# Token mixer, slice stage: the constant row of the slice logits added by a bf16 matmul of three parts onto PSUM; maximum and subtraction read PSUM

## The chip, the cores and the metric

One NeuronCore of a Trainium2 chip runs the whole program in one launch. The metric is the device time of that launch in microseconds (us), the median of several runs.

## What is computed

Eight blocks run one after the other on x (2048 tokens by 128 features), each on the layer norm of x and added to x: three graph attention layers, a neighbour average, two mixtures of experts, a state space block, and last the block of this change, a token mixer over 8 heads of 64 slices. Its first half, cut to what matters:

```python
xm = (x @ W_x.T + b_x).reshape(B, N, H, P).transpose(0, 2, 1, 3)
temp = jnp.maximum(temperature, 1e-06)
sw = jax.nn.softmax((xm @ W_slice.T + b_slice) / temp, axis=-1)     # 2048 tokens, 8 heads, 64 slices
snorm = sw.sum(2)
st = jnp.einsum('bhnc,bhng->bhgc', fx, sw) / (snorm + 1e-05)[..., None]
```

For one token the logits of all heads are one row of 512 numbers: the normed token times a 128 x 512 matrix, plus a row of 512 constants that is the same for every token (b_x @ W_slice.T + b_slice, divided by temp). Each head's 64 logits go through a softmax. The weights sw, summed against the tokens, give 64 slices per head, which a second state space block works on; sw then spreads its result back over the tokens.

## The kernel before, in words

Every engine runs its own straight program, written out by hand, and the engines meet at semaphores. The eight stages follow one another (`STAGES`, L51); the change lies in the last one, `slice`.

**Setup of the stage.** `slice_weights_tensor` (L1543) puts the product of the two weight matrices into PSUM bank 0 and the constant row, the same on all 128 partitions, into bank 1. `slice_vector` (L1743) divides both by the temperature (L1750 to L1755) into `logit_w` and `logit_c`, then clears five buffers (L1758 to L1762). `logit_w` and `logit_c` lie in the memory of `adjT`, and most of the loop's buffers lie in `big`, so the trace names them so. TensorE (`slice_tensor`, L1565) waits for `s_logit_w`, makes the logits of tiles 0 and 1, and runs 26 matmuls on zeros (`warm`, L1591), which compute nothing.

**The loop.** The 2048 tokens are 16 tiles of 128. The loop is a hardware loop of three turns of four tiles and a fourth turn written out (`slice_groups`, L1559); GpSimd's has four turns. Two buffers alternate for each step, and `on_tile(eng, g, name, k)` (L1512) waits until step `name` is done for tile k. Tile i goes through:

- TensorE L1572: logits of tile i (f32, 128 x 512) into PSUM bank i % 2. It waits until tile i - 2 has left that bank (`s_add`).
- VectorE, `centred`: L1770 adds `logit_c` to the bank, into `s_logit` in SBUF; L1773 takes the maximum of each head; L1776 subtracts it, `s_logit` from and to SBUF.
- ScalarE L1670: exp.
- VectorE L1786 and L1790: sum of each head and its reciprocal.
- GpSimd L1734: weights sw = exp times reciprocal; L1738: sw added to the running sum `s_acc`.
- TensorE L1581: sw against the tokens into bank 2; L1585: four transposes of sw into bank 3 or 4.
- ScalarE L1692: copy of the transposes to `sw_T`; L1678 and L1679: copies of the operands of tile i + 4.

What sets the order around the change is the way the tiles are interleaved, on TensorE and on VectorE:

```python
for i in range(4):                    # TensorE, slice_tensor
    logits(g, i + 2)                  # L1578
    on_tile(pe, g, "s_sw", i)         # then L1581 and L1585 of tile i
for i in range(4):                    # VectorE, slice_vector
    centred(g, i + 1)                 # L1783
    on_tile(dve, g, "s_exped", i)     # then L1786 and L1790 of tile i
```

**After the loop.** TensorE sums `s_acc` over the partitions (L1594) when GpSimd has added tile 15; what follows is a chain of small steps that all hang on it.

Of the kernel before, what the change touches and what calls it, by code (L numbers as in the profile page):

```python
# [18 lines left out]
BF16 = mybir.dt.bfloat16  # L19
F32R = mybir.dt.float32r  # L20
I32 = mybir.dt.int32
ALU = mybir.AluOpType
ACT = mybir.ActivationFunctionType
AX = mybir.AxisListType

P = 128
# [22 lines left out]
SI = 512  # L49
# [4 lines left out]
def program(nc, t, outs):  # L54
    with ExitStack() as ctx:
        def sb(name, shape, dt=F32):
            return ctx.enter_context(nc.sbuf_tensor(name, shape, dt))
# [9 lines left out]
        def later(name, count):  # L67
            return reused[name][1] + count

        def S(name):  # L70
            name = reused.get(name, (name,))[0]
            if name not in sems:
                sems[name] = ctx.enter_context(nc.semaphore(name))
            return sems[name]
# [5 lines left out]
        ps = ctx.enter_context(nc.psum_tensor("ps", [P, 8, 512], F32))  # L80
# [119 lines left out]
        def in_adj(n, rows=P):  # L200
            a_o[0] += n
            assert a_o[0] <= NT * N // 2
            return adj_words[0:rows, a_o[0] - n:a_o[0]]
# [18 lines left out]
        logit_w = in_adj(SI)  # L222
        logit_c = in_adj(SI)
# [18 lines left out]
        s_logit = big[:, o5:o5 + 1024].rearrange("p (b n) -> p b n", b=2)  # L242
        s_exp = big[:, o5 + 1024:o5 + 2048].rearrange("p (b n) -> p b n", b=2)
        s_sw = big[:, o5 + 2048:o5 + 3072].rearrange("p (b n) -> p b n", b=2)
        s_acc = big[:, o5 + 3072:o5 + 3584]
        s_hT = big[:, o5 + 3584:o5 + 4096].rearrange("p (i n) -> p i n", n=P)
# [4 lines left out]
        s_max = sb("s_max", [P, 2, SH])  # L251
        s_sum = sb("s_sum", [P, 2, SH])
        s_rec = sb("s_rec", [P, 2, SH])
        before = sb("before", [SG, SG])
        low = sb("low", [SG, SG])

        block = ctx.enter_context(nc.Block())

# [1253 lines left out]
        def on_tile(eng, g, name, k):  # L1512

            eng.wait_ge(S(name), g * 4 + (k + 1 + 2))
# [14 lines left out]
        def after_mamba(name, count):  # L1529
            return reused[name][1] + count  # L1530

        TILES = ["s_logits", "s_add", "s_maxed", "s_sub", "s_exped", "s_summed", "s_rec", "s_sw", "s_acc", "s_A",
                 "s_turned", "s_swT", "s_stagedT", "s_staged"]
        S_LOADED = 16 * 15
        HPARTS = [(0, P), (1, P), (2, P), (3, P), (4, NS), (5, NS)]
# [1 line left out]
        def heads8(ap, rows, w):  # L1537
            return ap.unsqueeze(2).to_broadcast([rows, SH, w])

        def by_head(ap):  # L1540
            return ap.rearrange("p (h g) -> p h g", h=SH)
# [22 lines left out]

        def slice_tensor(pe, n):  # L1565
            pe.wait_ge(S("s_logit_w"), 2)
            pe.wait_ge(S("s_cleared"), 1)

            def logits(g, i):
                on_tile(pe, g, "s_stagedT", i)  # L1570
                on_tile(pe, g, "s_add", i - 2)
                pe.matmul(ps[:, i % 2, :], s_hT[:, i % 4, :], logit_w, start=True, stop=True)\  # L1572
                    .then_inc(S("s_logits"), 1)

            def body(g, last):
                for i in range(4):
                    if not (last and i >= 2):
                        logits(g, i + 2)  # L1578
                    on_tile(pe, g, "s_sw", i)
                    on_tile(pe, g, "s_staged", i)  # L1580
                    pe.matmul(ps[:, 2, :], s_h[:, i, :], s_sw[:, i % 2, :], start=False, stop=False,  # L1581
                              skip_group_check=True).then_inc(S("s_A"), 1)
                    on_tile(pe, g, "s_swT", i - 2)
                    for k in range(4):
                        mm = pe.transpose(ps[:, 3 + i % 2, k * P:(k + 1) * P], s_sw[:, i % 2, k * P:(k + 1) * P],  # L1585
                                          ident[:, :])
                    mm.then_inc(S("s_turned"), 1)

            logits(0, 0)
            logits(0, 1)  # L1590
            warm(pe, 3, 26)  # L1591
            slice_groups(pe, body)
# [4 lines left out]
            for k in range(4):  # L1597
                mm = pe.matmul(ps[:, 6, k * P:(k + 1) * P], wfx_T[:, k * P:(k + 1) * P], A_T[:, k * P:(k + 1) * P],
                               start=True, stop=True)
# [5 lines left out]
            for k in range(4):  # L1605
                mm = pe.matmul(ps[0:SG, 1, 0:2 * SH], st_T[:, k, :], hy_in[:, k, SI * 2 + 2 * NS:HYP],
                               start=(k == 0), stop=(k == 3))
            mm.then_inc(S("y_dt_in"), 1)
            for q, w in HPARTS:
                c0 = SI + q * P if q < 4 else 2 * SI + (q - 4) * NS  # L1610
                for k in range(4):
                    mm = pe.matmul(ps[0:w, 3, q * SG:(q + 1) * SG], hy_in[:, k, c0:c0 + w], st_T[:, k, :],
                                   start=(k == 0), stop=(k == 3))
# [32 lines left out]
            for c in range(4):  # L1646
                for k in range(4):
                    mm = pe.matmul(ps[:, 3, c * SG:(c + 1) * SG], hy_out[:, k, c * P:(c + 1) * P], yg_T[:, k, :],
                                   start=(k == 0), stop=(k == 3))
# [8 lines left out]
            for c in range(NG):  # L1658
                for i in range(4):
                    at = (4 * c + i) * P  # L1660
                    for k in range(4):
                        mm = pe.matmul(ps[:, 4 + c, i * P:(i + 1) * P], sw_T[:, k, at:at + P], slice_w[:, k, :],  # L1662
                                       start=(k == 0), stop=(k == 3))
# [79 lines left out]
        def slice_vector(dve, n):  # L1743
            dve.wait_ge(S("logits_loaded"), later("logits_loaded", 16 * 5))
            dve.tensor_scalar(temp_b, temp_b, 1e-6, None, ALU.max).then_inc(S("s_temp"), 1)
            dve.wait_ge(S("s_temp"), later("s_temp", 1))
            dve.reciprocal(temp_b, temp_b).then_inc(S("s_temp"), 1)
            dve.wait_ge(S("s_weights"), later("s_weights", 1))
# [6 lines left out]
            dve.tensor_tensor(by_head(logit_c), by_head(logit_c), heads8(temp_b, P, SG), ALU.mult)\  # L1755
                .then_inc(S("s_logit_w"), 1)

            dve.memset(s_acc, 0.0).then_inc(S("s_zeroed"), 1)  # L1758
            dve.memset(ones[:, :], 1.0).then_inc(S("s_zeroed"), 1)
            dve.memset(block_o[:, :, :], 0.0).then_inc(S("y_block"), 1)  # L1760
# [5 lines left out]
            def centred(g, i):  # L1766
                b = i % 2
                on_tile(dve, g, "s_logits", i)
                on_tile(dve, g, "s_exped", i - 2)
                dve.tensor_tensor(s_logit[:, b, :], ps[:, b, :], logit_c, ALU.add).then_inc(S("s_add"), 1)  # L1770
                on_tile(dve, g, "s_add", i)
                on_tile(dve, g, "s_sub", i - 2)
                dve.tensor_reduce(s_max[:, b, :], by_head(s_logit[:, b, :]), AX.X, ALU.max)\  # L1773
                    .then_inc(S("s_maxed"), 1)
                on_tile(dve, g, "s_maxed", i)
                dve.tensor_tensor(by_head(s_logit[:, b, :]), by_head(s_logit[:, b, :]),  # L1776
                                  heads8(s_max[:, b, :], P, SG), ALU.subtract).then_inc(S("s_sub"), 1)

            def body(g, last):
                for i in range(4):  # L1780
                    b = i % 2
                    if not (last and i == 3):
                        centred(g, i + 1)  # L1783
                    on_tile(dve, g, "s_exped", i)
                    on_tile(dve, g, "s_rec", i - 2)
                    dve.tensor_reduce(s_sum[:, b, :], by_head(s_exp[:, b, :]), AX.X, ALU.add)\  # L1786
                        .then_inc(S("s_summed"), 1)
                    on_tile(dve, g, "s_summed", i)
                    on_tile(dve, g, "s_sw", i - 2)
                    dve.reciprocal(s_rec[:, b, :], s_sum[:, b, :]).then_inc(S("s_rec"), 1)  # L1790

            centred(0, 0)
            slice_groups(dve, body)
            dve.wait_ge(S("s_loaded"), later("s_loaded", S_LOADED))
# [148 lines left out]
        CREDITS |= {name: 2 for name in CHUNKS}  # L1943
        CREDITS |= {name: 2 for name in TILES}

# [59 lines left out]
        @block.vector  # L2005
        def _(dve):
            for s in STAGES:
                if s[:3] == "gnn":
                    gat_vector(dve, "L" + s[3], NORMS[s])
                if s[:3] == "moe":  # L2010
                    moe_vector(dve, "L" + s[3], NORMS[s])
                if s == "mamba":
                    mamba_vector(dve, NORMS[s])
                if s == "slice":
                    slice_vector(dve, NORMS[s])
                if s == "sage":
                    sage_vector(dve, NORMS[s])
# [15 lines left out]
        @block.tensor  # L2033
        def _(pe):
            gat_setup_tensor(pe)
            for s in STAGES:
                if s == "slice":
                    slice_weights_tensor(pe, need[s])
                if s[:3] == "gnn":
                    gat_tensor(pe, "L" + s[3], NORMS[s])  # L2040
                if s[:3] == "moe":
                    moe_tensor(pe, "L" + s[3], NORMS[s])
                if s == "mamba":
                    mamba_tensor(pe, NORMS[s])
                if s == "slice":
                    slice_tensor(pe, NORMS[s])
                if s == "sage":
                    sage_tensor(pe, NORMS[s])
# [72 lines left out]
```

## Time and profile before

| | |
|---|---|
| median of 3 runs | 1016.23 us (1015.99 to 1017.48) |
| the profiled execution | 1017.77 us, its span 1016.0 us |
| busy over the span | PE 927.3, DVE 786.5, ACT 605.4, POOL 221.9 us |
| mean granted clock of TensorE | 0.956 |
| the chain that ended last, by engine | PE 63%, DVE 21%, issue 8%, ACT 4%, DMA 2%, POOL 1% |
| busy from 900 to 920 us (slice loop) | PE 12.78, DVE 17.95, ACT 7.55, POOL 13.37 of 20 us |
| busy from 920 to 940 us (slice loop) | PE 13.61, DVE 18.24, ACT 7.77, POOL 12.93 of 20 us |

PE is TensorE, DVE VectorE, ACT ScalarE, POOL GpSimd. The last two rows are the stretch of the change: it runs from about 892 to 956 us. A busy share says how much an engine worked, not whether its work was waited for; for that one reads the order of the instructions in time.

### The profile page before, as it was taken

What the parts mean: (1) busy time and instruction counts of PE and PEld (TensorE: products, weight loads), DVE (VectorE), ACT (ScalarE), POOL (GpSimd) and SP (SyncE); (2) the same over time, 40 slices, a digit from 0 to 9 for tenths busy, and PEclk for the clock granted to TensorE, in tenths of its full rate; (3) what the DMA queues carried; (4) which work ended last, traced back from release to release, by engine and by line L of the source; (5) the groups of instructions that cost most, each with busy time, mean ns of one, the idle gap of its engine ahead of it and who ended that gap; (6) DMA issues with size and microseconds to landing.
All of it is one profiled execution on the core that took longest, in us unless ns stands there. A gap on an engine that the chain in (4) does not pass through costs nothing.

```text
span 1016.0 us, 16830 instructions
## 1 busy us (share of the span) xinstructions
PE 927.3 (91%) x5679; PEld 741.4 (73%) x5679; DVE 786.5 (77%) x1620; ACT 605.4 (60%) x1126; POOL 221.9 (22%) x192
## 2 busy tenths in 40 slices
PE   6999999989988889887999999999989999976798
PEld 5998777669975545556667878787779999932467
DVE  4897799848978886873457999999748999688751
ACT  5795688857735444423024888888677787524230
POOL 2001366000013475542200122220000000036600
PEclk9998999999999997878999999999989999989989
DMA  9920322100000000001002111120000000030001
GB/s 198 212 45 2 109 104 103 42 1 1 2 1 1 1 1 1 1 5 38 1 1 68 63 62 62 67 98 13 1 1 1 2 2 2 15 148 0 1 1 42
DMA packets 29410, 38.54 MB, mean 38 GB/s; under 512 B 4672, under 2 KB 25808, under 8 KB 27280
## 3 DMA queue, kind: packets, MB, share of 16 engines
q1 hardware_dynamic: 21024, 29.28, 8.8%
q0 software_dynamic: 8320, 8.39, 5.0%
q8 instruction: 40, 0.66, 0.3%
q14 instruction: 26, 0.21, 0.1%
HBM read 44.87 MB, written 1.18 MB: 45 GB/s over the span
## 4 chain that ended last, share of the span: by engine, by line
PE 63%; DVE 21%; issue 8%; ACT 4%; DMA 2%; POOL 1%; DVEq 0%; ACTq 0%; SPq 0%; POOLq 0%
PE ps L448 22%; PE ps L702 14%; DVE h_parts L861 5%; PE ps L1418 4%; DVE big L871 4%; PE ps L318 3%; DVE big L1270 2%; DMA adjT<-in_adjT 2%; PE ps L1662 1%; PE ps L1061 1%; PE ps L422 1%; PE ps L326 1%; PE ps L990 1%; DVE stats L272 1%; PE ps L763 1%
## 5 line engine op out<-in xcount | busy, mean ns | idle before, releaser
L448 PE MATMUL ps<-G,big 128*128 128x129 f32 x2048 | 234.5, 275 | 1.3 <-DVE big L574 1.1
L448 PEld LDWEIGHTS ps<-G,big 128*128 128x128 f32 x2048 | 231.1, 192 | 2.5 <-DVE big L574 2.5
L574 DVE SCALAR_TENSOR_TENSOR big<-big,F,adjT 128x512 f32<-128x512 f32 x256 | 184.2, 747 | 29.6 <-PE ps L448 6.9
L702 PE MATMUL ps<-h_parts,w_parts 128*128 128x512 f32 x576 | 163.4, 393 | 7.3 <-DVE h_parts L861 7.1
L510 ACT ACTIVATE big<-ps,KF 128x512 f32<-128x512 f32 x256 | 157.6, 704 | 18.4 <-DVE big L574 14.1
L702 PE MATMUL ps<-hT_parts,w_parts 128*128 128x512 f32 x576 | 164.0, 395 | 0.5 <-PE ps L745 0.5
L871 DVE TENSOR_TENSOR big<-big 128x512 f32<-128x512 f32 x192 | 142.0, 743 | 10.0 <-ACT big L790 7.9
L861 DVE TENSOR_TENSOR h_parts<-big,h_parts 128x512 fp32r<-128x512 f32 x192 | 144.9, 756 | 1.1
L783 ACT CAST h_parts<-big 128x512 fp32r<-128x512 f32 x192 | 118.5, 617 | 37.9 <-DVE big L871 37.8
L790 ACT ACTIVATE big<-ps,b_T 128x512 f32<-128x512 f32 x192 | 130.9, 686 | 15.8 <-PE ps L702 14.9
L702 PEld LDWEIGHTS ps<-h_parts,w_parts 128*128 128x128 f32 x576 | 106.6, 188 | 37.8 <-issue 8.5
L702 PEld LDWEIGHTS ps<-hT_parts,w_parts 128*128 128x128 f32 x576 | 109.3, 191 | 26.4 <-ACT big L790 2.3
L897 POOL CAST w_parts<-expert_in 128x256 fp32r<-128x256 f32 (+1 forms) x32 | 45.7, 1429 | 295.1 <-PE ps L702 211.7
L318 PE MATMUL ps<-zeros 128*128 128x256 bf16 x682 | 84.0, 282 | 4.9 <-DVE x L1466 4.2
L318 PEld LDWEIGHTS ps<-zeros 128*128 128x128 bf16 x682 | 68.5, 102 | 18.6 <-DVE x L1466 4.6
L1734 POOL TENSOR_TENSOR big<-big,s_rec 128x512 f32<-128x512 f32 x16 | 16.7, 1041 | 228.5 <-DVE s_rec L1790 228.5
L311 ACT ACTIVATE big<-x,shift,rstd 128x128 f32<-128x128 f32 x64 | 28.1, 486 | 32.6 <-DVE shift L300 32.6
L1270 DVE SCALAR_TENSOR_TENSOR big<-big,conv_w 128x512 f32<-128x512 f32 (+1 forms) x48 | 39.3, 824 | 8.7 <-ACT big L1106 8.3
L1418 PE MATMUL ps<-big,adjT 128*128 128x385 bf16 x256 | 43.3, 327 | 0.0
L899 POOL TENSOR_TENSOR w_parts<-expert_in,w_parts 128x256 fp32r<-128x256 f32 (+1 forms) x32 | 40.3, 1258 | 2.6
L331 ACT COPY hT<-ps 128x512 f32<-128x512 f32 x32 | 18.5, 580 | 33.7 <-PE ps L326 33.5
L1418 PEld LDWEIGHTS ps<-big,adjT 128*128 128x128 bf16 x256 | 25.0, 98 | 16.6
(300 smaller groups left out, 1194.3 us busy)
## 6 DMA issues: line engine op xcount, KB each, us to landing
big<-comb_L SPq DMA_DIRECT2D x14, 1024.0 KB, 5.0
adjT<-in_adjT POOLq DMA_DIRECT2D x8, 1024.0 KB, 31.4
expert_in<-in_L_ffn_W SPq DMA_DIRECT2D x16, 256.0 KB, 5.0
adjT<-in_L_hyinT SPq DMA_DIRECT2D x1, 2336.0 KB, 10.0
expert_in<-in_L_ffn_W SPq DMA_DIRECT2D x16, 128.0 KB, 4.4
x<-in_x SPq DMA_DIRECT2D x4, 256.0 KB, 4.5
adjT<-in_L_hyoutT SPq DMA_DIRECT2D x1, 1024.0 KB, 5.0
out<-x SPq DMA_DIRECT2D x4, 256.0 KB, 2.3
```

What stands on the lines that cost most here:

```text
L318: pe.matmul(ps[:, bank, 0:256], zeros[:, 0:P], zeros[:, 0:256], start=True, stop=True)
L448: mm = pe.matmul(ps[:, b0 + i // 2, i % 2 * VC:(i % 2 + 1) * VC], PR[:, j % SLOTS, i * P:(i + 1) * P], G[:, sign, j, :], start=(j == 0 and ...
L510: act.activation(scaled[:, j % AHEAD, :], ps[:, 6 + k % 2, :], ACT.Identity, bias=0.0, scale=KF[:, sign, j:j + 1]).then_inc(S("scaled"), 1)
L574: dve.scalar_tensor_tensor(PR[:, j % SLOTS, :], scaled[:, j % AHEAD, :], F[:, sign, j:j + 1], adjT[:, j, c * 512:(c + 1) * 512], ALU.min i ...
L702: mm = pe.matmul(out, w[p], xs[q], start=flags["first"] and step == 0, stop=flags["first"] and step == 2, skip_group_check=not flags["first"])
L783: act.copy(h_parts[:, 0, i % RING, :], act_h[:, i % RING, :]).then_inc(S("h_hi"), 1)
L790: act.activation(act_h[:, i % RING, :], ps[:, 4 + i % RING, :], ACT.Gelu if L == "L0" else ACT.Relu, bias=b1_T[L][:, bass.ds(jj * (2 * HC[ ...
L861: dve.tensor_tensor(h_parts[:, 1, i % RING, :], act_h[:, i % RING, :], h_parts[:, 0, i % RING, :], ALU.subtract).then_inc(S("h_lo"), 1)
L871: dve.tensor_tensor(act_h[:, i % RING, :], act_h[:, i % RING, :], comb_b[:, s, c * 512:(c + 1) * 512], ALU.mult).then_inc(S("prod"), 1)
L897: pool.tensor_copy(w_parts[:, s, w, 0, 0:H], raw).then_inc(S("w_hi"), 1)
L1270: dve.scalar_tensor_tensor(conv[0:w, q, :], conv_raw[0:w, q, k:k + 512], conv_w[0:w, q, k:k + 1], conv[0:w, q, :], ALU.mult, ALU.add).then ...
L1418: mm = pe.matmul(ps[:, b, 0:PW], adjT[:, j, i * P:(i + 1) * P], sage_y[:, j, 0:PW], start=(j == 0), stop=(j == NT - 1))
```

## The change

Each token's constant row is now added by TensorE. A matmul whose 128 x 128 stationary operand is all ones adds, to every row of the output, the sum of the moving operand's 128 rows. The moving operand `c_parts` is zero but for rows 0, 32 and 64, which hold three bf16 parts of the constant row: its rounded value, the rounded rest, and the rest of that. The result of the f32 matmul stays open (`stop=False`) and the bf16 matmul closes it. The adding instruction on VectorE (old L1770) is gone, the maximum and the subtraction read the PSUM bank, and the bank is free again after the subtraction (`s_sub`) in place of the addition.

```diff
-        TILES = ["s_logits", "s_add", "s_maxed", "s_sub", "s_exped", "s_summed", "s_rec", "s_sw", "s_acc", "s_A",
+        TILES = ["s_logits", "s_maxed", "s_sub", "s_exped", "s_summed", "s_rec", "s_sw", "s_acc", "s_A",
...
         def slice_tensor(pe, n):
             pe.wait_ge(S("s_logit_w"), 2)
+            pe.wait_ge(S("s_c_parts"), 5)
             pe.wait_ge(S("s_cleared"), 1)
 
             def logits(g, i):
                 on_tile(pe, g, "s_stagedT", i)
-                on_tile(pe, g, "s_add", i - 2)
-                pe.matmul(ps[:, i % 2, :], s_hT[:, i % 4, :], logit_w, start=True, stop=True)\
+                on_tile(pe, g, "s_sub", i - 2)
+                pe.matmul(ps[:, i % 2, :], s_hT[:, i % 4, :], logit_w, start=True, stop=False)
+                pe.matmul(ps[:, i % 2, :], ones_bf[:, :], c_parts[:, :], start=False, stop=True)\
                     .then_inc(S("s_logits"), 1)
...
             dve.tensor_scalar(temp_b, temp_b, 1e-6, None, ALU.max).then_inc(S("s_temp"), 1)
+            dve.memset(ones_bf[:, :], 1.0).then_inc(S("s_c_parts"), 1)
+            dve.memset(c_parts[:, :], 0.0).then_inc(S("s_c_parts"), 1)
+            dve.wait_ge(S("s_c_parts"), 2)
...
+            dve.wait_ge(S("s_logit_w"), 2)
+            dve.tensor_copy(c_parts[0:1, :], logit_c[0:1, :]).then_inc(S("s_c_parts"), 1)
+            dve.wait_ge(S("s_c_parts"), 3)
+            dve.tensor_tensor(c_rest[0:1, :], logit_c[0:1, :], c_parts[0:1, :], ALU.subtract).then_inc(S("s_c_rest"), 1)
+            dve.wait_ge(S("s_c_rest"), 1)
+            dve.tensor_copy(c_parts[32:33, :], c_rest[0:1, :]).then_inc(S("s_c_parts"), 1)
+            dve.wait_ge(S("s_c_parts"), 4)
+            dve.tensor_tensor(c_parts[64:65, :], c_rest[0:1, :], c_parts[32:33, :], ALU.subtract)\
+                .then_inc(S("s_c_parts"), 1)
...
                 on_tile(dve, g, "s_exped", i - 2)
-                dve.tensor_tensor(s_logit[:, b, :], ps[:, b, :], logit_c, ALU.add).then_inc(S("s_add"), 1)
-                on_tile(dve, g, "s_add", i)
                 on_tile(dve, g, "s_sub", i - 2)
-                dve.tensor_reduce(s_max[:, b, :], by_head(s_logit[:, b, :]), AX.X, ALU.max)\
-                    .then_inc(S("s_maxed"), 1)
+                dve.tensor_reduce(s_max[:, b, :], by_head(ps[:, b, :]), AX.X, ALU.max).then_inc(S("s_maxed"), 1)
                 on_tile(dve, g, "s_maxed", i)
-                dve.tensor_tensor(by_head(s_logit[:, b, :]), by_head(s_logit[:, b, :]),
+                dve.tensor_tensor(by_head(s_logit[:, b, :]), by_head(ps[:, b, :]),
                                   heads8(s_max[:, b, :], P, SG), ALU.subtract).then_inc(S("s_sub"), 1)
```

Three places show it in the order of the instructions. The first is VectorE in the middle of the loop, one tile of `centred`, then the sum and reciprocal of the tile before; before the change:

```order
L1514 REGISTER_ALU
L1770 TENSOR_TENSOR big<-ps,adjT 128x512
L1773 TENSOR_REDUCE s_max<-big 128x8
L1776 TENSOR_TENSOR big<-big,s_max 128x512
L1786 TENSOR_REDUCE s_sum<-big 128x8
L1790 RECIPROCAL s_rec<-s_sum 128x8
```

and with it:

```order
L1517 REGISTER_ALU
L1788 TENSOR_REDUCE s_max<-ps 128x8
L1790 TENSOR_TENSOR big<-ps,s_max 128x512
L1800 TENSOR_REDUCE s_sum<-big 128x8
L1804 RECIPROCAL s_rec<-s_sum 128x8
```

One instruction of 128 x 512 is gone, and the two behind it read `ps`. The second place is TensorE in the loop, from the transposes of one tile to those of the next; before:

```order
L1585 MATMUL ps<-ident,big 128x128 x4
L1514 REGISTER_ALU
L1572 MATMUL ps<-adjT,big 128x512
L1581 MATMUL ps<-big 128x512
L1585 MATMUL ps<-ident,big 128x128 x4
```

and now:

```order
L1517 REGISTER_ALU
L1576 MATMUL ps<-adjT,big 128x512
L1577 MATMUL ps<-c_parts,ones_bf 128x512
L1586 MATMUL ps<-big 128x512
L1590 MATMUL ps<-ident,big 128x128 x4
```

The bf16 matmul (L1577) stands between the logits and the matmul that waits for GpSimd. The third place is VectorE in the setup of the stage, with the change:

```order
L1750 TENSOR_SCALAR expert_in<-expert_in 128x8
L1751 MEMSET ones_bf 128x128
L1752 MEMSET c_parts 128x256
L1755 RECIPROCAL expert_in<-expert_in 128x8
L1758 TENSOR_TENSOR adjT<-ps,expert_in 128x512
L1760 TENSOR_TENSOR adjT<-ps,expert_in 128x512
L1763 TENSOR_TENSOR adjT<-adjT,expert_in 128x512
L1767 CAST c_parts<-adjT 1x512
L1769 TENSOR_TENSOR c_rest<-adjT,c_parts 1x512
L1771 CAST c_parts<-c_rest 1x512
L1773 TENSOR_TENSOR c_parts<-c_rest,c_parts 1x512
L1775 MEMSET big 128x512
```

Two memsets come in ahead of the wait for the weights, and four instructions on one partition between `logit_c` (L1763) and the memsets; TensorE's first logits wait for the fourth.

## Rows read from the trace of the kernel before

**Rows 1.** Groups by line, VectorE, whole span: busy us, mean ns; idle before, releaser.
```profile
L1776 DVE TENSOR_TENSOR big<-big,s_max 128x512 f32<-128x512 f32 x16 | 17.6, 1100 | 0.6
L1770 DVE TENSOR_TENSOR big<-ps,adjT 128x512 f32<-128x512 f32 x16 | 11.0, 689 | 4.2 <-PE ps L1572 3.4 <-issue 0.7
...
L1492 DVE TENSOR_REDUCE sage_sum<-ps 128x128 f32<-128x384 f32 x16 | 8.6, 538 | 0.0
...
L366 DVE COPY value_w<-gat_pack 128x512 f32<-128x512 f32 x1 | 0.7, 735 | 0.0
```

**Rows 2.** One line, L1776: duration in ns, minimum, median, maximum.
```profile
L1776 DVE TENSOR_TENSOR big<-big,s_max x16: 691/1048/1604, 896.1 to 949.8; 128x512 f32<-128x512 f32 x16
```

**Rows 3.** Timeline of one period of the loop: start us, duration us, engine, line.
```profile
903.55 0.20 DVE L1790 RECIPROCAL s_rec<-s_sum 128x8 f32<-128x8 f32 x1
...
903.72 0.69 DVE L1770 TENSOR_TENSOR big<-ps,adjT 128x512 f32<-128x512 f32 x1
903.84 1.04 POOL L1734 TENSOR_TENSOR big<-big,s_rec 128x512 f32<-128x512 f32 x1 [1.46 <-DVE s_rec L1790]
...
904.93 1.12 PE L1581 MATMUL ps<-big 128*128 128x512 f32 x2 [1.51 <-POOL big L1734]
904.96 1.26 POOL L1738 TENSOR_TENSOR big<-big 128x512 f32<-128x512 f32 x1
905.17 1.60 DVE L1776 TENSOR_TENSOR big<-big,s_max 128x512 f32<-128x512 f32 x1
...
905.90 0.60 PE L1585 MATMUL ps<-ident,big 128*128 128x128 f32 x4
...
906.33 1.02 PE L1572 MATMUL ps<-adjT,big 128*128 128x512 f32 x2
...
906.69 0.67 DVE L1786 TENSOR_REDUCE s_sum<-big 128x8 f32<-128x512 f32 x1
...
907.40 0.20 DVE L1790 RECIPROCAL s_rec<-s_sum 128x8 f32<-128x8 f32 x1
907.50 0.63 ACT L1670 ACTIVATE big<-big 128x512 f32<-128x512 f32 x1
907.57 0.69 DVE L1770 TENSOR_TENSOR big<-ps,adjT 128x512 f32<-128x512 f32 x1
```

**Rows 4.** Timeline, VectorE ahead of GpSimd's first instruction.
```profile
898.15 0.69 DVE L1776 TENSOR_TENSOR big<-big,s_max 128x512 f32<-128x512 f32 x1
898.76 0.68 DVE L1786 TENSOR_REDUCE s_sum<-big 128x8 f32<-128x512 f32 x1
```

**Rows 5.** Timeline of the stage's start, VectorE and TensorE.
```profile
890.30 0.69 DVE L1750 TENSOR_TENSOR adjT<-ps,expert_in 128x512 f32<-128x512 f32 x1 [4.28 <-PE ps L1551]
...
892.37 3.78 PE L1572 MATMUL ps<-adjT,big 128*128 128x512 f32 x4 [1.57 <-DVE adjT L1755]
...
894.65 0.69 DVE L1770 TENSOR_TENSOR big<-ps,adjT 128x512 f32<-128x512 f32 x1 [0.16 <-PE ps L1572]
...
895.95 3.44 PE L318 MATMUL ps<-zeros 128*128 128x256 bf16 x26
...
899.22 1.02 PE L1572 MATMUL ps<-adjT,big 128*128 128x512 f32 x2
...
900.28 0.69 DVE L1770 TENSOR_TENSOR big<-ps,adjT 128x512 f32<-128x512 f32 x1 [0.61 <-PE ps L1572]
```

**Rows 6.** Windows, TensorE: stretch, length, busy, granted clock, DMA share, GB/s.
```profile
890.00:892.00 2.00, 0.80 (x4) 0.50 0.98 406
...
896.00:897.00 1.00, 1.00 (x7) 0.59 0.87 374
```

**Rows 7.** The page's groups: TensorE's bf16 matmuls of 385 columns.
```profile
L1418 PE MATMUL ps<-big,adjT 128*128 128x385 bf16 x256 | 43.3, 327 | 0.0
```

**Rows 8.** Timeline of the loop's end: weights of tile 14, and the sum over partitions.
```profile
951.56 1.04 POOL L1734 TENSOR_TENSOR big<-big,s_rec 128x512 f32<-128x512 f32 x1 [1.46 <-DVE s_rec L1790]
...
956.40 1.06 PE L1594 MATMUL ps<-big,ones 128*128 128x512 f32 x2
```

More of the change, by code:

```diff
@@ L255, in program @@
         low = sb("low", [SG, SG])
+        ones_bf = sb("ones_bf", [P, P], BF16)
+        c_rest = sb("c_rest", [P, SI])
+        c_parts = sb("c_parts", [P, SI], BF16)
         block = ctx.enter_context(nc.Block())
```

## The prediction

> **What bounds the kernel now.** I read the busy table and the windows first: in the slice loop VectorE is busy some 18 of 20 us, everything else 14 or less, so VectorE is the engine to look at. The groups by line [rows 1] then show one line out of step: the subtraction L1776 takes 1100 ns in the mean, while the addition L1770, of the same size, takes 689. Its single durations run from 691 to 1604 ns [rows 2], so it is not slow by itself; something holds it. The timeline tells what [rows 3]: GpSimd's L1738 runs from 904.96 to 906.22, the subtraction starts at 905.17 inside it and ends at 906.77, which is 0.55 us after GpSimd has finished. Ahead of GpSimd's first instruction the same subtraction takes 0.69 and lets the sum start 0.61 after it [rows 4]. So a subtraction with both inputs in SBUF stands still while GpSimd's add runs. The addition L1770 reads one input from PSUM and one from SBUF, runs from 903.72 under GpSimd's L1734 of 903.84 [rows 3], and in none of its 16 times is it stretched (mean 689) [rows 1].
>
> One tile costs VectorE what lies between two reciprocals: 907.40 - 903.55 = 3.85 us [rows 3]. It is 0.17 from reciprocal to addition, 1.45 for addition and maximum together (903.72 to 905.17, 0.72 each), 1.52 for the held subtraction (905.17 to 906.69) and 0.71 for the sum. VectorE has no gap there: it is the bound, and no other engine is.
>
> **What it removes.** The addition, 0.72 per tile. And the hold: the subtraction now reads PSUM and one SBUF tensor, as L1770 does, so I price it at its free pitch, 0.61 [rows 4]. VectorE's tile becomes 0.72 + 0.61 + 0.71 + 0.17 = 2.21 us in place of 3.85. Were VectorE still the bound, 16 tiles would give back 26 us. They will not, because of what is late next.
>
> Reading PSUM is priced as reading SBUF: L1770, with PSUM, has 689 ns and the free L1776, with SBUF alone, 691 [rows 1, 2]; a maximum over PSUM is nearest to L1492, 538 ns for 384 elements [rows 1], which for 512 is 717 at most (538 x 512/384), and less by whatever part of it is fixed; I leave its pitch at 0.72. The Trainium skill speaks against the change here: "VectorE: DVE Perf Modes", section on the TRN2 errata, gives a VectorE instruction from PSUM a fixed cost of 120 cycles against 58 from SBUF, 65 ns more; by it, an estimate, two such instructions add 0.13 us to a period of two tiles, about 0.9 us in all, and the result would be 1011.8 in place of 1010.9. The pair 689 and 691 does not bear the rule out, and the sum goes by the pair.
>
> **What is late next.** The tiles are interleaved so that a circle forms. GpSimd makes the weights of tile k; TensorE, in its order, then does L1581 and L1585 of tile k and the logits of tile k + 3; VectorE, in its order, must take maximum and subtraction of tile k + 3 before the sum and reciprocal of tile k + 2; and GpSimd's weights of k + 2 wait for those. So two tiles cannot pass faster than once round. From the starts in [rows 3]: weights 903.84 to L1581 904.93, 1.09; to the transposes 905.90, 0.97; to the logits 906.33, 0.43. From logits to VectorE's start, where VectorE was waiting for them: 899.22 to 900.28, 1.06 [rows 5]. Then the new bf16 matmul. Its 512 columns are priced from 256 matmuls of 385 columns with 43.3 us of busy time [rows 7]: 0.169 each, times 512/385, is 0.22 us. Then maximum 0.72, subtraction 0.61, sum 0.71, reciprocal to GpSimd 0.29 (903.55 to 903.84). The circle: 1.09 + 0.97 + 0.43 + 1.06 + 0.22 + 0.72 + 0.61 + 0.71 + 0.29 = 6.10 us for two tiles, 3.05 per tile. It beats VectorE's own 2.21 and TensorE's (0.97 + 0.43 + 1.06 + 0.22 = 2.68), so **the bound moves from VectorE to this circle**. ScalarE keeps clear of it: exp stands 3.66 us behind the weights and ends at 4.29 (907.50 + 0.63 - 903.84) [rows 3], while the circle asks for it at 5.10. GpSimd's two instructions, 1.04 and 1.26, fit too.
>
> The bf16 matmul's price is bounded by 0.22, nothing but its columns, and 0.43, were it run at half clock as in the setup. Below 0.22 nothing can be had, its columns have to pass. I take 0.22, since TensorE runs at full clock in the loop.
>
> **The setup.** The two memsets lie in VectorE's wait of 4.28 us for TensorE [rows 5] and cost nothing; they are a few tenths long, so that cover is not at risk. The four instructions on one partition lie in the open: TensorE's first logits, at 892.37 [rows 5], now wait for them. Nearest rows: the copy L366, 735 ns, and a subtraction, 691 [rows 1, 2]; at 0.72 each 2.9 us. An instruction on one partition has no row here; a half of that, if casts run faster, is the lower end, 735 and a little the upper. TensorE starts the logits at 895.3. Its granted clock is 0.50 there, 1.2 GHz, and rises to 2.4 only near 896.8 (0.59 in the mean of the stretch 896 to 897), 4.4 us after it resumed work [rows 6]; I let it rise 4 to 5 us after 895.3, so the first two logits are slow as before (3.78 us), and their two bf16 matmuls take 0.45 each: until 899.9 or 900.0. The 26 matmuls on zeros took 3.27 (895.95 to 899.22) and take about 3.1. The logits of tile 2 start at 903.1, not 899.22: **the setup loses 3.9 us**. VectorE's five memsets are 2.9 later as well, but end ahead of the logits and are hidden.
>
> **The sum.** Logits of tile 2 at 903.1; TensorE is through them at about 904.3 and does tile 0, whose weights are ready; logits of tile 3 follow 1.40 later (904.93 to 906.33 in [rows 3]), at 905.7. VectorE takes tile 3 at 905.7 + 1.28 = 907.0; weights of tile 2 follow 0.72 + 0.61 + 0.71 + 0.29 later, at 909.3. Six circles to tile 14: 909.3 + 6 x 6.10 = 945.9. For the turns of the hardware loop, which show as issue time (0.7 us on L1770 [rows 1]) and of which only GpSimd's three lie on the circle, I add 0.4: 946.3. Before, it was 951.56 [rows 8]. What follows, 4.84 us until L1594 and the whole chain behind it, is bound by GpSimd, TensorE and the chain, and moves as it stands. Gain: 951.56 - 946.3 = 5.3 us: about 9 in the loop against 3.9 in the setup.
>
> The profiled execution took 1017.77 with a span of 1016.0, 1.5 above the median of the runs; it would take 1012.5, and the median 1016.23 - 5.3 = **1010.9 us**.
>
> **The rivals.**
>
> 1. *The hold stays.* If the subtraction waits for GpSimd although it reads PSUM (it still reads s_max from SBUF), its pitch is 1.52, not 0.61, and each circle 7.01. Six and one first passage, 7 x 0.91 = 6.4 us, eat the gain: 1017.3. For it speaks only that s_max is in SBUF; against it L1770, which had the same mix of inputs. 5 in 100.
> 2. *The bf16 matmul costs more than its columns.* If weights of another type are not loaded under the f32 passes, or the clock is late by a few us in the setup, each circle grows by 0.1 to 0.4 or the setup by 1 to 3: 1012 to 1014. Against it: each matmul of [rows 7] has a weight load of its own, and they pass in 0.169. 18 in 100. In the extreme the bf16 matmul stands alone like any logits, 1.06 in place of 0.22, and 7 x 0.84 = 5.9 us end at no change.
> 3. *TensorE stays at half clock (the slower side).* TensorE is now idle from 890.8, when its setup work ends, to 895.3, 4.5 us in place of 1.6, and the clock was already at 0.50 then [rows 6]. If the 26 matmuls on zeros do not bring it back, the loop, in which TensorE works two thirds of the time, runs at 1.2 GHz: the TensorE part of the circle (0.97 + 0.43 + 0.22 and some 0.9 of the logits) doubles, 2.5 us more per circle. The point of decision is two circles, 12 us at half clock; through six it is 15 us: 1026. Against it: before, 4.4 us of work were enough, and here 7.7 us are one block. 5 in 100.
> 4. *The setup costs less.* One-partition instructions at half the price and no loss at the loop's turns: 1009. 7 in 100.
>
> That the change would not do what it says is ruled out by the order of the instructions.
>
> **How the numbers follow.** The forecast has 65 in 100. About 0.2% (2.0 us) is what a measurement of this kernel can tell from no change. Faster by more than that, below 1014.2: the forecast, rival 4 and nearly all of rival 2, 0.88. Within: rival 1 and the extreme of rival 2, 0.07. Slower: rival 3, 0.05. The range takes rival 4 at one end and a circle with 0.2 more and a clock 1.5 late at the other: 1008.6 to 1013.9; what is left out is the end of rival 2, and rivals 1 and 3.
>
> **What would show it.** In the profile after: the subtraction at 0.69 in the minimum and the maximum; the maximum likewise; VectorE waiting for TensorE's L1577 in each tile, some 0.8 us; reciprocals 3.05 apart; logits of tile 2 near 903.1 and L1594 near 951.1, all else being equal. The prediction is wrong in its mechanism if the subtraction still reaches 1.6, if VectorE has no waits in the loop, or if the distance of reciprocals is not near 3.05; it is wrong in a size if only the setup is off.

## The result, and the profile after

| | before | after |
|---|---|---|
| median | 1016.11 us (4 runs, 1015.56 to 1017.48) | 1008.53 us (4 runs, 1006.57 to 1010.3) |
| ratio | | 0.9923, 95% interval 0.9909 to 0.9938 |
| the profiled execution | 1017.77 us, span 1016.0 | 1010.3 us, span 1008.5 |
| busy of VectorE | 786.5 us | 773.2 us |
| mean granted clock of TensorE | 0.956 | 0.959 |

The kernel became 7.6 us faster; 5.3 were forecast, and 1008.53 lies 0.07 under the range. In a second set of runs it had 1007.99 us (ratio 0.9904, interval 0.9884 to 0.9923). To read where the time went I use one mark in every profile, the start of the stage's first instruction on VectorE, the one on the temperature, called **the stage's start** here. It lies at 885.62 us before and 886.50 after: what comes earlier is the same program, and its own length differs by some us from execution to execution.

**The subtraction.** The groups by line, VectorE, from 880 to 1008 us, columns as in [rows 1], and below them the single durations of the subtraction as in [rows 2]:

```profile
L1790 DVE TENSOR_TENSOR big<-ps,s_max 128x512 f32<-128x512 f32 x16 | 11.1, 691 | 0.5
L1788 DVE TENSOR_REDUCE s_max<-ps 128x8 f32<-128x512 f32 x16 | 11.1, 691 | 14.0 <-PE ps L1577 9.5 <-remote 3.2 <-ACT big L1675 0.7
L1800 DVE TENSOR_REDUCE s_sum<-big 128x8 f32<-128x512 f32 x16 | 10.8, 675 | 0.7 <-ACT big L1675 0.7
```

```profile
L1790 DVE TENSOR_TENSOR big<-ps,s_max x16: 690/691/692, 898.9 to 945.3; 128x512 f32<-128x512 f32 x16
```

The mean of 1100 ns has become 691, with 2 ns between the shortest and the longest, where [rows 2] had 691 to 1604. The hold worked in both directions, which the prediction did not say. Where the subtraction began first, before the change, it was GpSimd's add that stretched (timeline, VectorE and GpSimd):

```profile
916.71 0.69 DVE L1776 TENSOR_TENSOR big<-big,s_max 128x512 f32<-128x512 f32 x1
916.73 1.81 POOL L1738 TENSOR_TENSOR big<-big 128x512 f32<-128x512 f32 x1 [0.16 <-POOL big L1734]
```

Its 16 durations were 1261 to 1809 ns before and are 1263 to 1276 after. And VectorE now waits 14.0 us ahead of its maximum, 9.5 of them for TensorE's bf16 matmul: it is no longer the bound.

**The loop.** The timeline of one circle after the change, answering to [rows 3]:

```profile
907.06 1.04 POOL L1739 TENSOR_TENSOR big<-big,s_rec 128x512 f32<-128x512 f32 x1 [1.78 <-DVE s_rec L1804]
...
908.16 1.12 PE L1586 MATMUL ps<-big 128*128 128x512 f32 x2 [1.09 <-POOL big L1739]
...
909.12 0.60 PE L1590 MATMUL ps<-ident,big 128*128 128x128 f32 x4
...
909.56 1.02 PE L1576 MATMUL ps<-adjT,big 128*128 128x512 f32 x2
...
910.84 0.69 DVE L1788 TENSOR_REDUCE s_max<-ps 128x8 f32<-128x512 f32 x1 [1.48 <-remote]
...
911.56 0.69 DVE L1790 TENSOR_TENSOR big<-ps,s_max 128x512 f32<-128x512 f32 x1
...
912.17 0.68 DVE L1800 TENSOR_REDUCE s_sum<-big 128x8 f32<-128x512 f32 x1
...
912.88 0.20 DVE L1804 RECIPROCAL s_rec<-s_sum 128x8 f32<-128x8 f32 x1
...
913.16 1.04 POOL L1739 TENSOR_TENSOR big<-big,s_rec 128x512 f32<-128x512 f32 x1 [1.34 <-DVE s_rec L1804]
```

From weights to the weights two tiles on, 913.16 - 907.06 = 6.10 us, piece by piece 1.10, 0.96, 0.44, 1.28, 0.72, 0.61, 0.71, 0.28: the circle as forecast. Over all six circles from tile 2 to tile 14 it is 37.5 us or 6.25 each: three take 6.09 or 6.10, and the three in which a turn of the hardware loop falls 6.24 to 6.56.

**The setup.** Timeline, VectorE and TensorE, answering to [rows 5]:

```profile
893.16 0.41 DVE L1767 CAST c_parts<-adjT 1x512 bf16<-1x512 f32 x1
893.61 0.68 DVE L1769 TENSOR_TENSOR c_rest<-adjT,c_parts 1x512 f32<-1x512 f32 x1
894.32 0.42 DVE L1771 CAST c_parts<-c_rest 1x512 bf16<-1x512 f32 x1
894.77 0.68 DVE L1773 TENSOR_TENSOR c_parts<-c_rest,c_parts 1x512 bf16<-1x512 f32 x1
...
895.55 2.04 PE L1576 MATMUL ps<-adjT,big 128*128 128x512 f32 x2 [3.98 <-DVE c_parts L1773]
...
903.46 1.02 PE L1576 MATMUL ps<-adjT,big 128*128 128x512 f32 x2
```

The logits of tile 2 come 16.96 us after the stage's start (903.46 - 886.50), against 13.60 before: the setup costs 3.4 us.

**Behind the loop.** The sum over partitions (L1594, now L1599) starts 65.3 us after the stage's start, against 70.8: 5.5 us earlier, setup and loop together, where 5.3 were forecast. But from that sum to the end the span is 59.6 us before and 56.7 after, and there nothing was changed. TensorE's 48 small matmuls show it, first before, then after (timeline, TensorE):

```profile
966.65 7.32 PE L1612 MATMUL ps<-adjT 128*128 128x64 f32 x48
```

```profile
962.01 4.86 PE L1617 MATMUL ps<-adjT 128*128 128x64 f32 x48
```

and the windows of 1 us say why, before (columns as in [rows 6]):

```profile
967.00:968.00 1.00, 1.00 (x11) 1.00 0.00 0
968.00:969.00 1.00, 1.00 (x9) 0.75 0.00 0
969.00:970.00 1.00, 1.00 (x7) 0.50 0.00 0
...
974.00:975.00 1.00, 1.00 (x2) 0.50 0.00 0
975.00:976.00 1.00, 1.00 (x3) 0.83 0.00 0
```

From 968.5 to 975.3 us TensorE had half its clock, 1.2 GHz. Just ahead it had been idle twice, 0.75 us at 961.6 and 0.6 us at 965.5. In the profile after the same instructions with the same two waits lie at 952 to 966 us, and every window there has 1.00.

So: 5.5 from the stage, 2.9 from the stretch behind it, less 0.9 by which this execution came later to the stage's start: 7.5, the difference of the spans of the two profiled executions.

### The profile page after: what moved, and what is told of

Same layout as the page of the kernel before. It is cut to its first block, busy times and chain, and to the rows that moved or that the text cites. A ratio compares the mean times of both kernels' runs of the same rounds, so it can differ in the third digit from the quotient of the medians.

```text
span 1008.5 us, 16835 instructions
## 1 busy us (share of the span) xinstructions
PE 926.5 (92%) x5691; PEld 741.9 (74%) x5695; DVE 773.2 (77%) x1610; ACT 605.7 (60%) x1126; POOL 221.0 (22%) x192
## 4 chain that ended last, share of the span: by engine, by line
PE 62%; DVE 23%; issue 8%; ACT 4%; POOL 1%; DMA 0%; DVEq 0%; another core or an unknown queue 0%; ACTq 0%; SPq 0%; POOLq 0%
PE ps L451 22%; PE ps L705 14%; DVE h_parts L864 5%; PE ps L1421 4%; DVE big L874 4%; PE ps L321 3%; DVE big L1273 3%; PE ps L384 1%; PE ps L425 1%; PE ps L1667 1%; PE ps L329 1%; DVE stats L275 1%; POOL big L1739 1%; PE ps L1064 1%; PE ps L993 1%
## 5 line engine op out<-in xcount | busy, mean ns | idle before, releaser
L793 ACT ACTIVATE big<-ps,b_T 128x512 f32<-128x512 f32 x192 | 131.0, 687 | 15.8 <-PE ps L705 14.9
L321 PE MATMUL ps<-zeros 128*128 128x256 bf16 x682 | 86.1, 286 | 4.9 <-DVE x L1469 4.2
```

What stands on the lines that cost most here:

```text
L321: pe.matmul(ps[:, bank, 0:256], zeros[:, 0:P], zeros[:, 0:256], start=True, stop=True)
L793: act.activation(act_h[:, i % RING, :], ps[:, 4 + i % RING, :], ACT.Gelu if L == "L0" else ACT.Relu, bias=b1_T[L][:, bass.ds(jj * (2 * HC[ ...
```

## The experiments

**Theory A**: in the loop a circle of weights, logits and softmax sets the pace, and the rest of the gain is TensorE's clock behind the loop. **B**: the pace is an engine's own work. **C**: the rest lies in the instructions of the tail. The table has, from each profile, the logits of tile 2 and the sum over partitions from the stage's start, the time from that sum to the end, and the medians.

| run | median us (runs) | ratio to before (95%) | logits of tile 2 | sum over partitions | behind it |
|---|---|---|---|---|---|
| before_again | 1017.66 (12) | 1.0009 (0.9993 to 1.0025) | 13.6 | 70.7 | 59.6 |
| again | 1007.99 (5) | 0.9904 (0.9884 to 0.9923) | 16.9 | 65.2 | 56.8 |
| e1_no_const | 1006.65 (5) | 0.9903 (0.9884 to 0.9921) | 13.6 | 60.4 | 59.6 |
| e2_sub_psum | 1009.14 (6) | 0.9921 (0.9901 to 0.9941) | 13.6 | 66.7 | 56.7 |
| e3_double | 1012.9 (8) | 0.9963 (0.9947 to 0.9979) | 17.4 | 67.2 | 59.6 |
| e4_fill_before | 1013.49 (12) | 0.9968 (0.9956 to 0.998) | 13.6 | 70.8 | 56.7 |
| e5_fill_after | 1007.64 (6) | 0.9922 (0.9901 to 0.9943) | 16.9 | 65.2 | 56.7 |
| e6_setup | 1007.34 (6) | 0.9921 (0.9898 to 0.9944) | 12.6 | 63.2 | 56.8 |
| e7_order | 1005.06 (4) | 0.9889 (0.9871 to 0.9908) | 12.7 | 60.1 | 59.6 |
| e8_all | 1000.69 (6) | 0.9859 (0.9833 to 0.9884) | 12.7 | 60.2 | 56.8 |
| e9_shift | 1013.21 (12) | 0.9973 (0.9955 to 0.999) | 16.9 | 67.1 | 59.5 |
| e10_memsets | 1002.8 (5) | 0.9875 (0.9851 to 0.9899) | 13.4 | 59.3 | 56.8 |

**Both kernels once more.** No edit.

> The changed kernel once more, to see how its time spreads and whether TensorE's half-clock stretch after the loop, there in the profile before (968.75 to 975.3 us) and absent in the one after, comes and goes. Theory A (circle of weights in the loop, and TensorE's clock after it): the loop repeats to a tenth, the sum over partitions again about 5.5 us earlier than before relative to the stage's start, and executions differ by 1 to 3 us with the half-clock stretches; 1007 to 1010. Theory C (the extra gain lies in the instructions themselves): the same tail in each execution, and no half-clock stretch there.

> The kernel before once more. Theory A2 (whether the tail has a half-clock stretch hangs on where it lies behind the stage's start, and repeats for one kernel): the stretch again, from about 12 us after the sum over partitions, the tail behind that sum 59.6 us, as in the first profile. Rival G (chance of each execution): it may be absent, the tail 56.7 us.

Measured: each lies in the stage to a tenth where it lay in its first profile, tail included, with the half-clock stretch in the kernel before and none in the changed one. Single executions still spread by 3 to 5 us (again 1004.9 to 1008.3, before_again 1013.4 to 1018.5) with the mean granted clock (1018.5 us at 0.956, 1013.4 at 0.963); so executions of one kernel are not all alike. The profiles show where a good part of that lies: ahead of the stage, where all these kernels run the same program, TensorE had half clock for 54.6 us in all, by the trace's clock records, in the profile with the earliest start of the stage (e8, 880.87) and for 75.1 in the one with the latest (e9, 887.36; in the first profile before it was 75.1 too, with the start at 885.62). A difference of 1 or 2 us between medians of 4 to 6 executions therefore says little here; the times counted from the stage's start say more. The tail is not chance alone, since both kernels showed theirs twice.

**The constant row left out.**

```diff
-                pe.matmul(ps[:, i % 2, :], s_hT[:, i % 4, :], logit_w, start=True, stop=False)
-                pe.matmul(ps[:, i % 2, :], ones_bf[:, :], c_parts[:, :], start=False, stop=True)\
+                pe.matmul(ps[:, i % 2, :], s_hT[:, i % 4, :], logit_w, start=True, stop=True)\
```

and without the memsets, casts and subtractions that prepare it.

> The changed kernel without the bf16 matmul and without the setup of its operands; it leaves out the constant row. Theory A: the circle is 0.22 shorter, seven passages 1.5 us, and the setup 3.4 us shorter, so 4.9 us less than the changed kernel, about 1003.6 us, reciprocals 2.9 to 3.0 us apart. Rival B (TensorE's own work sets the pace of the loop): 16 x 0.22 = 3.5 and 3.4, 6.9 us less, 1001.6.

Measured: the sum over partitions 4.85 us earlier than in the changed kernel (60.4 against 65.3), 4.9 expected; weights of tile 2 to tile 14 in 36.2 us against 37.5, so 0.21 per circle for the bf16 matmul. Rival B, which wanted 6.9, falls. But the median fell by 1.3 only: the tail took 59.6 us here. I had not expected that.

**The subtraction from PSUM alone.**

```diff
-                on_tile(pe, g, "s_add", i - 2)
+                on_tile(pe, g, "s_sub", i - 2)
...
-                dve.tensor_tensor(by_head(s_logit[:, b, :]), by_head(s_logit[:, b, :]),
+                dve.tensor_tensor(by_head(s_logit[:, b, :]), by_head(ps[:, b, :]),
```

> The kernel before with one part of the change alone: the subtraction reads PSUM, the addition and the maximum stay as they were; it leaves the constant row out of the subtraction's input. Theory A: no subtraction over 0.70 us, VectorE's tile 2.93 us, but the circle with the addition in it is 5.88 + 0.72 = 6.60, 3.30 per tile: about 4.8 us less than before, 1011.4. Rival B (VectorE's own work sets the pace): 2.93 per tile, about 9 us less, 1007. Rival D (the hold does not come from the two SBUF inputs): subtractions up to 1.6 us remain, 1016.

The subtraction's durations, in the source view of its line:

```profile
L1776 DVE TENSOR_TENSOR big<-ps,s_max x16: 691/692/692, 894.8 to 944.0; 128x512 f32<-128x512 f32 x16
```

The hold is gone, and all that was changed is where one input lies and, with it, which step frees the bank. The Trainium skill states this, in "SBUF — State Buffer", section on who interferes with whom: a VectorE instruction with two SBUF inputs and a GpSimd instruction that reads SBUF exclude each other; one with at most one such input does not wait (in instructions without a two-port mode, as this one). The trace agrees, with 691 to 692 ns here and 690 to 692 in the changed kernel. The loop did not fall to VectorE's own 2.93 us per tile but to 3.36 (weights of tile 2 to 14 in 40.35 us), near the circle's 3.30. Weights of tile 14 come 4.75 us earlier than before, where A said 4.8 and B 9; the sum over partitions only 4.1. The 0.6 between them is TensorE's clock: in this profile a half-clock stretch of 3.4 us lies at the loop's end, behind a wait of 2.25 us for GpSimd (timeline and windows, TensorE):

```profile
946.65 1.96 PE L1581 MATMUL ps<-big 128*128 128x512 f32 x2 [2.25 <-POOL big L1734]
```

```profile
946.00:947.00 1.00, 0.35 (x1) 0.90 0.00 0
947.00:948.00 1.00, 1.00 (x2) 0.50 0.00 0
```

The tail behind it was the short one, and the median fell by 7.3.

**Twice the bf16 matmul.**

```diff
+                pe.matmul(ps[:, i % 2, 0:256], zeros[:, 0:P], zeros[:, 0:256], start=False, stop=False)
+                pe.matmul(ps[:, i % 2, 256:512], zeros[:, 0:P], zeros[:, 0:256], start=False, stop=False)
                 pe.matmul(ps[:, i % 2, :], ones_bf[:, :], c_parts[:, :], start=False, stop=True)\
```

> The changed kernel with two more bf16 matmuls of 256 columns on zeros ahead of the one on the parts, so twice the columns. Theory A: each circle grows by 0.22 to 0.25, seven passages 1.5 to 1.8 us, the setup by 0.9 at half clock: 2.5 us more than the changed kernel, about 1011. Rival B (TensorE sets the pace): 3.5 in the loop, 4.4 in all. Rival E (weight loads between types stand in the open): 0.1 or more for each of the two, up to 4 us more.

Measured: the sum 2.0 us later than in the changed kernel, where A said 2.5, B 4.4 and E up to 4; weights of tile 2 to tile 14 in 38.6 us against 37.5, 0.19 per circle. So two more weight loads cost nothing that shows beyond the columns: rivals B and E fall, and so does the part of the prediction's rival 2 that rests on weight loads. The median rose by 4.9: 2.0, and 2.9 for a tail with the half-clock stretch, which this kernel has though its tail is the changed kernel's, instruction for instruction.

**The gaps behind the loop filled**, in the kernel before and in the changed one:

```diff
-            warm(pe, 6, 38)
+            warm(pe, 6, 45)
...
-            warm(pe, 1, 18)
+            warm(pe, 1, 23)
```

> The kernel before with its matmuls on zeros after the loop made more, 45 for 38 and 23 for 18, so that TensorE has no idle time of over 0.3 us between the loop's end and its 48 small matmuls. Theory A (the extra gain is TensorE's clock after the loop): the 48 matmuls take 4.8 us in place of 7.3, the half-clock stretch is gone, 2.4 us less than before, 1013.7. Theory C (it is not the clock): no change, 1016.1.

> The changed kernel with the same longer fills. Theory A: executions that fell into the half-clock stretch lose it, those that did not stay: the mean falls by 0 to 1.5 us and the spread becomes smaller, 1007.5. Theory C: no change.

The timeline of TensorE behind the loop, the kernel before with the fills:

```profile
952.39 1.07 PE L1594 MATMUL ps<-big,ones 128*128 128x512 f32 x2
953.29 5.08 PE L318 MATMUL ps<-zeros 128*128 128x256 bf16 x45
958.35 1.16 PE L1598 MATMUL ps<-adjT 128*128 128x128 f32 x8
959.35 2.67 PE L318 MATMUL ps<-zeros 128*128 128x256 bf16 x23
962.07 0.64 PE L1606 MATMUL ps<-adjT 128*64 128x16 f32 x8
...
962.64 4.86 PE L1612 MATMUL ps<-adjT 128*128 128x64 f32 x48
```

The sum over partitions lies where it lay before, 70.8 us after the stage's start, the 48 small matmuls take 4.86 us in place of 7.32, the tail 56.7, and the median falls by 3.0 (2.4 expected). That shows the cause of the long tail: the two idle times of TensorE, 0.75 and 0.6 us, filled together here, so which of them is needed is not shown. In the changed kernel, whose profiles have no such stretch, the fills give nothing measurable (1007.64 and 1007.99). The smaller spread that I had expected did not come: 1004.9 to 1010.9, against 1004.9 to 1008.3 in again.

**The tail moved.** In the changed kernel:

```diff
             pe.wait_ge(S("s_acc"), NT + 2)
+            warm(pe, 6, 17)
```

> The changed kernel with 17 matmuls on zeros ahead of the sum over partitions, 1.9 us, which move the tail and change nothing in it. Theory A2: the sum lies 67.2 us after the stage's start, where it lay in e3, and the tail gets the half-clock stretch, 59.6 us: 1.9 + 2.9 = 4.8 us more than the changed kernel, 1012.8. Rival G: 1.9 us more, 1009.9, tail 56.7.

TensorE in that kernel, timeline and windows of 2 us:

```profile
964.62 6.96 PE L1618 MATMUL ps<-adjT 128*128 128x64 f32 x48
```

```profile
964.00:966.00 2.00, 1.95 (x20) 1.00 0.00 0
966.00:968.00 2.00, 2.00 (x16) 0.72 0.00 0
968.00:970.00 2.00, 2.00 (x12) 0.50 0.00 0
```

Measured: 1013.21 us, 5.2 more than again's 1007.99, where 4.8 were expected, and the stretch is there. The same tail, 1.8 us later, has it. So the place of the tail decides, as far as one profiled execution of most of these kernels can say. Where the sum lay 60.1, 60.4, 67.1, 67.2 and 70.7 us behind the stage's start, the tail fell to half clock; where it lay at 63.2, 65.2 and 66.7, it did not (at 66.7, e2, the loop's end had it instead); with the gaps filled (59.3, 60.2, 65.2, 70.8) it never did. Theory C falls. Why these places and not others is open.

**The wait for the parts behind the f32 logits.**

```diff
-            pe.wait_ge(S("s_logit_w"), 2)
-            pe.wait_ge(S("s_c_parts"), 5)
+            pe.wait_ge(S("s_logit_w"), 1)
...
-            logits(0, 0)
-            logits(0, 1)
+            for i in range(2):
+                on_tile(pe, 0, "s_stagedT", i)
+                pe.wait_ge(S("s_bias_sum"), i)
+                pe.matmul(ps[:, i, :], s_hT[:, i, :], logit_w, start=True, stop=False)
+            pe.wait_ge(S("s_c_parts"), 5)
+            for i in range(2):
+                pe.matmul(ps[:, i, :], ones_bf[:, :], c_parts[:, :], start=False, stop=True)\
+                    .then_inc(S("s_logits"), 1)
```

> The changed kernel with TensorE's f32 logits of tiles 0 and 1 ahead of the wait for the constant's parts, which only the two bf16 matmuls now wait for. Theory A: the f32 passes go under the four instructions on one partition, logits of tile 2 some 3.5 us earlier, 1005.0. Rival F (what delays the logits of tile 2 is the clock and the 26 matmuls on zeros, not the wait): under 1.5 us less.

A miss in part. The logits of tile 2 come 4.4 us earlier, where A said 3.5. TensorE, at work again sooner, is back at full clock 7.8 us after the stage's start in this profile, and only 14.8 after it in the changed kernel's, which can account for the difference. But the sum comes only 2.1 earlier: VectorE's five memsets, behind the casts, end 11.3 us after the stage's start and hold the first maximum. The median, with executions from 1003.5 to 1010.6 us, cannot be told from the changed kernel's.

**Another order.** On top of e6, TensorE issues `logits(g, i + 3)` between the weights' matmul and the transposes, and ScalarE `exps(g, i + 2)` ahead of its copy:

```diff
-                    if not (last and i >= 2):
-                        logits(g, i + 2)
                     on_tile(pe, g, "s_sw", i)
...
+                    if not (last and i >= 1):
+                        logits(g, i + 3)
                     on_tile(pe, g, "s_swT", i - 2)
```

> As the one before, and TensorE issues the logits of tile i + 3 between the weights' matmul and the transposes of tile i, ScalarE's exp of tile i + 2 ahead of its copy of tile i. Theory A: the transposes, 0.43, leave the circle, 5.67 for two tiles, 2.84 per tile: 7 x 0.43, about 2.6 us less, 1002.4. Rival B (TensorE's own 2.68 or another engine sets the pace): under 0.5 us less.

Measured: weights of tile 2 to 14 in 34.7 us against 37.3, 0.44 less per circle; the transposes leave the circle with just their 0.43. The sum comes 3.1 earlier than in e6, and in this profile the tail is again the long one, 2.8 more. The median, 1005.06, is 2.3 under e6's; 1002.4 was expected.

**That order with the gaps filled.** e7 and the edit of e4.

> The new order of logits, transposes and exps, with the longer matmuls on zeros after the loop. Theory A2: the loop as in e7 (sum over partitions 60.1 us after the stage's start), the half-clock stretch that e7 had after it gone, tail 56.7 us: 2.9 us less than e7, 1002.2. Rival G: tail by chance, no steady difference.

Measured: 1000.69 us, where 1002.2 was expected, the sum where e7 had it, the tail 56.8. This is the fastest version: 0.9859 of before. Of the 15.8 us to before's 1016.46 in the same set, the stage and its tail account for 13.4 in the profiles (10.6 up to the sum and 2.8 behind it); the rest lies ahead of the stage, where nothing was changed, and is no merit of this version.

**The memsets moved** ahead of `dve.wait_ge(S("s_weights"), ...)`, on top of e8.

> e8 with VectorE's five memsets ahead of its wait for the stage's weights. Theory: they go under VectorE's wait of 3.8 us for TensorE, the first maximum starts 2 us earlier, weights of tile 0 at 12.6 us behind the stage's start in place of 14.9, sum over partitions 1.5 to 2.2 us earlier: 1000.3. Rival F (TensorE's 26 matmuls on zeros hold the loop's start): 0 to 0.5 us.

Measured: the sum 0.9 us earlier than in e8, not 1.5 to 2.2. The memsets do go under the wait, but in this profile TensorE's half-clock stretch in the setup lasts 6.8 us against 3.4 in e8, and the logits of tile 2 come 0.7 later. The median, 1002.8, is no better than e8's.

## Why the prediction was right and wrong

- **What bounds the kernel, and the hold.** Right. The subtraction is at 0.69 in all 16 cases; e2 shows that the second SBUF input was the cause. Rival 1 is out.
- **Reading PSUM costs what reading SBUF costs.** Right: 691 ns for the subtraction, as free before; the maximum 691 where it was 686. The rule of the Trainium skill ("VectorE: DVE Perf Modes", section on the TRN2 errata) that gives PSUM 65 ns more does not show here.
- **VectorE's tile before.** The 3.85 us are one period, not the mean. From tile 2 to tile 14 the loop took 43.88 us, 3.66 per tile, and once in each turn VectorE did wait, 0.84 to 0.93 us, for TensorE's logits; so a loop bound by VectorE alone would have given back 23 us, not 26. The forecast, which subtracts from the measured 951.56, does not use that number.
- **The circle.** Right in kind and in size: 6.10 us where nothing disturbs it. Three changes of one piece moved it as its sum says: 0.21 for the bf16 matmul (e1), 0.44 for the transposes (e7), and e2's addition to 6.7 against 6.60. What the turns of the loop add was set too low: 37.5 us for six circles, 0.9 over 36.6, where 0.4 were put; that is 3.12 per tile for the 3.05.
- **The setup.** Put too dear by half a us: 3.4 measured, 3.9 forecast. The casts take 0.41 and 0.42, not 0.72: the four instructions 2.4 us, not 2.9. Half clock lasted to 901.3, 5.8 us after TensorE resumed, later than the 4 to 5 allowed. The setup's half us and the turns cancel, and from the logits of tile 2 to its weights it was 6.0 us for 6.2: weights of tile 14 come 5.5 us earlier, for 5.3. That the stage came out so close is in part luck.
- **What follows the loop. This is the step that failed**: "What follows, 4.84 us until L1594 and the whole chain behind it, is bound by GpSimd, TensorE and the chain, and moves as it stands." The 4.84 held. The chain behind did not move as it stood: it was 59.6 us long with a half-clock stretch in it, and is 56.7 without. The profile before had that stretch in plain sight, and I took it for a fixed part of the tail. 1010.9 - 2.9 would have been 1008.0; measured 1008.53. That the median lies 0.07 under the range and not just inside it is chance, with executions from 1006.57 to 1010.3; the term of 2.9 that was put at nothing is not.
- **Rivals 2 and 4** came in small parts only: no dearer matmul, the clock in the setup 0.8 us later than allowed, and casts at 0.41. **Rival 3**, half clock in the loop, did not come. It looked for the clock's risk at the loop's start; the clock's part was behind the loop, and on the gaining side, for which the prediction had no case.

Shown: the hold's cause, the circle, the price of the bf16 matmul, and that the gaps behind the loop are what lets the clock fall there. Shown by e9 and fitting every other profile, but with one execution at most places: that the tail's place decides whether it does. Open: which rule makes one place fall and another not, which of the two gaps is needed, and why the stages ahead of this one have more half clock in some executions than in others.

## What to carry to other kernels

When one engine is busy nearly all the time in a loop, work out the time once round the dependences before counting its savings: here VectorE needed 23 us less for 16 tiles, and the loop gained 9. A duration that spreads from 0.69 to 1.60 us over equal instructions is a wait inside the instruction; look at what another engine is doing then, and where the inputs lie. And where a profile shows a half-clock stretch next to short idle times of TensorE, treat it as a term of its own, which here a shift of 2 us switched on, and compare versions from a fixed mark in the profile, or after the gaps have been filled.

## What the runs showed of the hardware

A copy with a cast of 512 elements from f32 to bf16 on one partition took 0.41 us on VectorE, a subtraction on one partition 0.68, as much as on 128. The bf16 matmul of 512 columns between f32 matmuls added its 0.21 us to the circle and nothing for its weights. A VectorE subtraction with two SBUF inputs that began during GpSimd's add took up to 1.60 us in place of 0.69; one that began just ahead of it stretched the add from 1.27 to 1.81. And with idle times of 0.75 and 0.6 us TensorE fell, at some places in the program, to 1.2 GHz for 6.8 us; with both filled it did not.
